# A selective-scan layer with its feed-forward neighbours: four-state drives from interleaved rows, diagonal matrices made by DMA, one more drive on GpSimd

## The chip, the cores and the metric

One core of a Trainium2 chip runs the whole program. The metric is the device time of one execution in microseconds (us). All data are 32-bit floats.

## The reference

The input is 32 sequences of 256 tokens with 128 channels. Four layers follow one another, each added to its input after a layer norm: linear attention, a feed-forward, a selective scan (Mamba), and the same feed-forward again. What matters here is the scan:

```
xc, z  = split(x @ W_in);   xc = silu(causal_conv4(xc))         # 256 inner channels
B      = (xc @ W_xproj)[..., 16:]                               # 16 values for each token
delta  = softplus(xc @ W_dt + b_dt);   dx = delta * xc
s[t]   = exp(delta[t] * A) * s[t-1] + dx[t] * B[t]              # 16 states for each channel
y[t]   = sum_n s[t, n] * B[t, n] + Dp * xc[t]
out    = (y * silu(z)) @ W_out
```

## The kernel before

Channels lie on the 128 partitions. A unit is two sequences, 512 columns (`UC`), so there are 16 units (`NU`), and the 256 inner channels are two halves h. Attention runs first, then `later_layers` joins the first feed-forward (`ffn1`), the scan over all units, and the second feed-forward (`ffn2`, whose first steps run beside the last unit).

In the scan a unit has 16 steps k (`NI`). Step k covers half h = k // 8 and the two states 2j and 2j+1 with j = k % 8, so one step handles 128 x 1024 values. For each step there is

- a drive, dx * B, by GpSimd (`drive`, L882, for the steps in `POOL_DRIVES`: 0, 1, 4, 5, 8, 9, 12) or by VectorE (L932, the other nine, out of a copy of dx in PSUM);
- two exponentials by ScalarE into a ring of three decay buffers (`exps`, L1319);
- two scans by VectorE (`scan`, L944), one for each state;
- a read-out. For 12 of the steps (`READS`) GpSimd multiplies the states by B (`read`, L888) and TensorE adds the result up (`total`, L1009). Steps 0 and 1, and 8 and 9, go another way: each two steps share a quad of state slots in which the four states of one token lie side by side. TensorE turns a quarter of the quad (`lift`, L1092), ScalarE copies it (`copy_lift`, L1311), and TensorE multiplies it by a diagonal matrix of B (`multiply`).

The rows B of a unit are stored to DRAM (L838) and spread from there over the 128 partitions in four loads of four rows (`spread_b`, L846; `b_all`, chunk c is rows 4c to 4c+3; steps 0, 1, 8 and 9 use chunk 0 and no other step does). The diagonal matrices come from four more loads (L850), and GpSimd then multiplies them by a mask, `mask_b` (L873).

The order on every engine is written by hand: each engine runs through units and steps in its own loop and meets the others at semaphores. On GpSimd `POOL_PLAN` says ahead of which read each drive stands: at k = 0 the drive of step 4, at 1 step 5, at 6 steps 8 and 9, at 8 step 12, at 14 steps 0 and 1 of the next unit. `mask_b` stands at k = 1, the layer norm's four small operations (`gpsimd_rstd`, L141 to L149) for the unit after next at k = 4, and `take_dx` (L866, dx of the next unit) at k = 11. A drive waits until its slot, used eight steps earlier, has been read out (`await_slot`). VectorE issues drive k + 2 just ahead of scan k, layer-norm statistics at k = 3, and `take_y` (L954) at k = 4 and 12. ScalarE puts its work for the next unit between the exponentials: `silu` at k = 2 with two table loads, `softplus_dt` at 5 and 7 (L1280 to L1285), `copy_delta` at 8 and 10 (L1291), `scalar_normalise` at 9. `turn_y` of the unit before, at k = 8 on TensorE, waits for the first `copy_delta`. SyncE issues all DMAs of `spread_b` in the order of its lines.

## Time and profile before

| What | us |
|---|---|
| median of 3 runs | 1231.8 (1228.54 to 1232.23) |
| profiled execution, own time | 1228.36 |
| its span | 1226.7 |
| VectorE busy | 1124.8 (92%) |
| GpSimd busy | 1101.9 (90%) |
| TensorE busy | 1023.7 (83%) |
| ScalarE busy | 870.4 (71%) |

The span runs from the first to the last recorded instruction, and the execution's own time is 1.7 us longer. Busy is the time in which an engine has an instruction in work. Two instructions of one engine can overlap in the records by up to 0.1 us, so the distance from one start to the next (the pitch) tells more of the cost of an instruction than its own duration. The chain that ended last in this execution is, by share of the span, 38% GpSimd, 13% "issue", 11% TensorE, 9% VectorE and 7% ScalarE. The attention and the first feed-forward take the first 350 us, the scan runs from there to about 1157 us, and the rest of the second feed-forward follows.

### The profile page before, as it was taken

The page shows a single profiled execution, that of the slowest core. Times are in us where ns is not written, and L with a number is a line of the kernel's source. Part 1 is how long each engine was busy: PE and PEld are TensorE (multiplying, and loading weights), DVE is VectorE, ACT ScalarE, POOL GpSimd, SP SyncE. Part 2 cuts the span into 40 slices and gives each one's busy share as a digit, 9 for nine tenths or more (in the row PEclk, how much of TensorE's full clock was granted, in tenths as well). Part 3 has the DMA queues.
Part 4 walks back from the last instruction along what each step waited for, and adds up shares of the span by engine and source line. Part 5 has one row for each costly group of instructions (what it writes and reads, how often), then busy time and mean ns, then how long its engine had stood idle before and what let it go on. Part 6 is the DMA issues. An engine that isn't in the chain of part 4 may idle for free.

```text
span 1226.7 us, 19899 instructions
## 1 busy us (share of the span) xinstructions
PE 1023.7 (83%) x6336; PEld 721.3 (59%) x6336; DVE 1124.8 (92%) x1644; ACT 870.4 (71%) x1571; POOL 1101.9 (90%) x803
## 2 busy tenths in 40 slices
PE   5999999958977987888878879888788887885798
PEld 3666666746644555565655646556556565563576
DVE  4999999978759999999999999999999999999978
ACT  3444444438668788788788887888878878875685
POOL 5888888859658999999999999999999999999886
PEclk9999999979999999999899999998999999988899
DMA  5000000000033123032130330312303213030012
GB/s 191 1 1 0 0 0 0 1 0 2 1 147 147 42 106 147 1 148 98 51 147 2 147 146 2 148 50 99 147 1 148 98 51 147 2 147 1 1 44 95
DMA packets 17911, 82.99 MB, mean 68 GB/s; under 512 B 3872, under 2 KB 4640, under 8 KB 9504
## 3 DMA queue, kind: packets, MB, share of 16 engines
q1 hardware_dynamic: 17824, 81.90, 16.9%
q8 instruction: 46, 0.75, 0.2%
q14 instruction: 41, 0.34, 0.1%
HBM read 77.17 MB, written 4.72 MB: 67 GB/s over the span
## 4 chain that ended last, share of the span: by engine, by line
POOL 38%; issue 13%; PE 11%; DVE 9%; ACT 7%; POOLq 0%; DVEq 0%; ACTq 0%
POOL mamba_states L888 19%; POOL mamba_states L882 13%; DVE mamba_states L944 5%; PE mamba_ps L1009 4%; ACT mamba_ps L1319 2%; POOL mamba_dx L866 2%; PE mamba_ps L1006 1%; PE mamba_ps L672 1%; POOL mamba_b_diag L873 1%; PE mamba_ps L667 1%; PE mamba_ps L656 1%; DVE mamba_states L932 1%; DVE ffn_stats L618 1%; POOL mamba_rstd L146 1%; DVE mamba_ps L611 1%
## 5 line engine op out<-in xcount | busy, mean ns | idle before, releaser
L944 DVE TENSOR_TENSOR_SCAN mamba_states<-mamba_ps,mamba_states 128x512 f32<-128x512 f32 x512 | 587.3, 1204 | 24.3 <-ACT mamba_ps L1319 21.5
L888 POOL TENSOR_TENSOR mamba_states<-mamba_states,mamba_b_all 128x1024 f32<-128x1024 f32 x192 | 451.4, 2370 | 13.1 <-DVE mamba_states L944 13.1
L1319 ACT ACTIVATE mamba_ps<-mamba_delta,mamba_a_neg 128x510 f32<-128x510 f32 x512 | 345.3, 687 | 96.9 <-DVE mamba_states L944 96.7
L882 POOL TENSOR_TENSOR mamba_states<-mamba_dx,mamba_b_all 128x1024 f32<-128x1024 f32 x112 | 264.5, 2383 | 0.1
L1009 PE MATMUL mamba_ps<-ident,mamba_states 128*128 128x128 f32 x1536 | 222.6, 294 | 19.1 <-POOL mamba_states L888 19.0
L1009 PEld LDWEIGHTS mamba_ps<-ident,mamba_states 128*128 128x128 f32 x1536 | 186.7, 151 | 80.7 <-issue 46.2
L932 DVE TENSOR_TENSOR mamba_states<-mamba_ps,mamba_b_all 128x1024 f32<-128x1024 f32 x144 | 173.2, 1203 | 5.8 <-issue 5.8
L394 PE MATMUL att_ps_sum<-att_kv,att_triangle 128*128 128x288 f32 x512 | 142.0, 410 | 18.8 <-POOL att_kv L264 18.0
L264 POOL TENSOR_TENSOR att_kv<-att_qk,att_v_one 128x1152 f32<-128x1152 f32 x64 | 137.7, 2172 | 8.9 <-DVE att_qk L307 7.6
L1006 PE MATMUL mamba_ps<-mamba_xt,conv_w 128*128 128x512 f32 x256 | 119.9, 601 | 5.8 <-ACT mamba_z_gate L1240 5.8
L394 PEld LDWEIGHTS att_ps_sum<-att_kv,att_triangle 128*128 128x128 f32 x512 | 91.1, 190 | 50.2 <-POOL att_kv L264 21.6
L1311 ACT COPY mamba_lifted_st<-mamba_ps 128x512 f32<-128x512 f32 x128 | 74.7, 584 | 53.6 <-PE mamba_ps L1092 53.6
L1092 PE MATMUL mamba_ps<-ident,mamba_states 128*128 128x128 f32 x512 | 79.6, 279 | 32.5 <-ACT mamba_lifted_st L1311 32.5
L325 DVE TENSOR_REDUCE att_num_den<-att_prod 128x144 f32<-128x1152 f32 x64 | 91.0, 1422 | 12.2 <-ACT att_prod L488 11.1
L316 DVE TENSOR_TENSOR att_prod<-att_ps_sum,att_qk 128x576 f32<-128x576 f32 x128 | 94.4, 738 | 4.8 <-PE att_ps_sum L394 4.8
L1092 PEld LDWEIGHTS mamba_ps<-ident,mamba_states 128*128 128x128 f32 x512 | 58.7, 142 | 61.9 <-issue 59.5
L1006 PEld LDWEIGHTS mamba_ps<-mamba_xt,conv_w 128*128 128x128 f32 x256 | 45.0, 190 | 48.0 <-issue 39.5
L1115 PE MATMUL mamba_ps<-ident,mamba_y_rows 128*128 128x128 f32 x128 | 23.2, 312 | 48.2 <-ACT mamba_delta L1291 48.2
L158 ACT ACTIVATE att_xn<-x_res,att_shift,att_rstd 128x128 f32 (+1 forms) x64 | 26.3, 482 | 49.9 <-POOL att_shift L149 49.9
L1006 PE MATMUL mamba_ps<-mamba_xc,w_dt 128*128 128x512 f32 x128 | 61.6, 605 | 0.0
L683 ACT ACTIVATE mamba_b_all<-x_res,ffn_shift,ffn_rstd 128x128 f32<-128x128 f32 x128 | 52.7, 485 | 12.0 <-POOL ffn_shift L596 12.0
L1009 PE MATMUL mamba_ps<-mamba_lifted_st,mamba_b_diag 128*32 128x128 f32 x1024 | 55.2, 288 | 1.7 <-ACT mamba_lifted_st L1311 1.4
(135 smaller groups left out, 1763.5 us busy)
## 6 DMA issues: line engine op xcount, KB each, us to landing
mamba_b_all<-b_rows SPq DMA_DIRECT2D x64, 1024.0 KB, 8.1
mamba_b_diag<-b_rows SPq DMA_DIRECT2D x64, 64.0 KB, 9.8
out_x<-x_res SPq DMA_DIRECT2D x16, 256.0 KB, 2.0
x_res<-in_x SPq DMA_DIRECT2D x1, 3584.0 KB, 13.6
x_res<-in_x SPq DMA_DIRECT2D x1, 512.0 KB, 3.9
conv_w<-in_conv_w SPq DMA_DIRECT2D x1, 512.0 KB, 4.5
b_rows<-mamba_b_t SPq DMA_DIRECT2D x16, 32.0 KB, 1.6
w_in<-in_W_in SPq DMA_DIRECT2D x1, 256.0 KB, 9.9
```

The costliest lines, as they stand in the source:

```text
L264: nc.gpsimd.tensor_tensor(kv[:, s, t], k.broadcast_to([P, H, HE, HD]), v.broadcast_to([P, H, HE, HD]), ALU.mult).then_inc(kv_ready, 1)
L316: nc.vector.tensor_tensor(out, sums, q.unsqueeze(3).broadcast_to([P, NBK, HB, HE, HD]), ALU.mult).then_inc(prod_ready, 1)
L325: nc.vector.tensor_reduce(num_den[:, t], prod[:, t, :, :, 0:HD + t], AX_X, ALU.add).then_inc(reduced, 1)
L394: op = nc.tensor.matmul(ps_sum[:, n % 2, b, 0:BC], triangle[:], kv[:, s, t, h:h + HB].rearrange("p h e d -> p (h e d)"), start=True, stop= ...
L882: nc.gpsimd.tensor_tensor(pair(k), dx[:, u % 2, h, :].unsqueeze(1).broadcast_to([P, GS, UC]), b_all[:, u % 2, GS * j:GS * (j + 1), :], ALU ...
L888: nc.gpsimd.tensor_tensor(states[:, k % NSC], states[:, k % NSC], b_all[:, u % 2, GS * j:GS * (j + 1), :], ALU.mult).then_inc(read_out, 1)
L932: nc.vector.tensor_tensor(pair(k), ps_dx.unsqueeze(1).broadcast_to([P, GS, UC]), b_all[:, u % 2, GS * j:GS * (j + 1), :], ALU.mult).then_i ...
L944: nc.vector.tensor_tensor_scan(flat, decay[:, n % ND].rearrange("p s t -> p (s t)"), flat, 0.0, ALU.mult, ALU.add).then_inc(scanned, 1)
L1006: return nc.tensor.matmul(out, lhsT, rhs, start=start, stop=stop)
L1009: return nc.tensor.matmul(out, lhsT, rhs, start=start, stop=stop, is_transpose=turned, skip_group_check=True)
L1092: op = nc.tensor.transpose(ps_st[:, b * P:(b + 1) * P], quad(k)[:, c0:c0 + P], consts["ident"][:])
L1319: nc.scalar.activation(decay[:, n % ND, :, 1:SEQ], seqs(delta[:, u % 2, h, :])[:, :, 1:SEQ], ACT.Exp, scale=a_neg[:, h, GS * j + g:GS * j ...
```

## The change

It has these parts.

1. From unit 1 on, the drives of steps 0 and 1, and of 8 and 9, are one GpSimd instruction over the whole quad (2048 values). For it the four rows of chunk 0 are stored a second time in DRAM with the four values of each token side by side (`quad_dram`), and chunk 0 is loaded from there. dx is repeated over the innermost four values. Unit 0 keeps the old form.
2. The drive of step 13 goes from VectorE to GpSimd (at k = 9), and the drives of the next unit's steps 0 and 1 stand at k = 13 and no longer at 14.
3. The mask is gone. A DRAM buffer is filled with zeros once, one DMA of 2048 single values writes the diagonals of a unit into it, and one load brings the matrix to SBUF.
4. Of the layer norm for the unit after next only the power stays on GpSimd (now at k = 5); the variance's epsilon and the shift are computed by VectorE (at k = 3 and 7).
5. The first `copy_delta` moves from k = 8 to 7, and `scalar_normalise` from 9 to 10.

```diff
+    def vector_var(self, dve, u):
+        dve.wait_ge(self.mean_ready, u + 1)
+        after(dve, self.rstd_ready, u)
+        self.nc.vector.tensor_scalar_add(self.var_eps[:], self.mean_var[:, :, 1], LN_EPS).then_inc(self.eps_ready, 1)
+    def gpsimd_inverse(self, pool, u):
+        pool.wait_ge(self.eps_ready, u + 1)
+        after(pool, self.xn_ready, u)
+        after(pool, self.shift_ready, u)
+        self.nc.gpsimd.tensor_tensor(self.rstd[:], self.var_eps[:], self.consts["neg_half"][:],
+                                     ALU.pow).then_inc(self.rstd_ready, 1)
+    def vector_shift(self, dve, u):
+        dve.wait_ge(self.rstd_ready, u + 1)
+        self.nc.vector.scalar_tensor_tensor(self.shift[:], self.mean_var[:, :, 0], -1.0, self.rstd[:], ALU.mult,
+                                            ALU.mult).then_inc(self.shift_ready, 1)
...
+    assert GROUPS == [0]
+    MIXED = (0, 8)
+    MIXED_CHUNKS = tuple(k // 2 for k in MIXED if k < NJ)
     READS = tuple(k for k in range(NI) if k not in QUAD_OF)
     NPR = len(READS)
-    POOL_DRIVES = (0, 1, 4, 5, 8, 9, 12)
-    POOL_PLAN = {0: (4,), 1: (5,), 6: (8, 9), 8: (12,), 14: (NI, NI + 1)}
+    POOL_DRIVES = (0, 1, 4, 5, 8, 9, 12, 13)
+    POOL_PLAN = {0: (4,), 1: (5,), 6: (8, 9,), 8: (12,), 9: (13,), 13: (NI, NI + 1,)}
...
-        b_diag = m.sb("b_diag", [P, 2, NG, UC])
+        b_diag = m.sb("b_diag", [P, 2, UC])
...
+            def load_chunk(u, c):
+                slot = b_all[:, u % 2, c * CN:(c + 1) * CN, :]
+                if u > 0 and c in MIXED_CHUNKS:
+                    sp.wait_ge(quad_stored[c], 16 * u)
+                    sp.dma_start(slot.rearrange("p r c -> p (r c)"),
+                                 quad_dram[u % 2, MIXED_CHUNKS.index(c)].partition_broadcast(P)).then_inc(
+                                     b_chunk[c], 16)
+                else:
+                    sp.dma_start(slot, b_dram[u % 2, c * CN:(c + 1) * CN, :].partition_broadcast(P)).then_inc(
+                        b_chunk[c], 16)
             def spread_b(u):
                 sp.wait_ge(b_t_ready, u + 1)
                 for c in range(CHUNKS):
                     after(sp, b_chunk[c], 16 * u)
-                after(sp, diag_loaded, 16 * QN * NG * u)
+                after(sp, diag_loaded, 16 * u)
                 sp.dma_start(b_dram[u % 2], b_t[:]).then_inc(b_saved, 16)
                 sp.wait_ge(b_saved, 16 * (u + 1))
+                if u > 0:
+                    for c in MIXED_CHUNKS:
+                        sp.dma_start(quad_dram[u % 2, MIXED_CHUNKS.index(c)].rearrange("(t r) -> r t", r=CN),
+                                     b_dram[u % 2, c * CN:(c + 1) * CN, :],
+                                     allow_slow_non_contiguous=True).then_inc(quad_stored[c], 16)
                 if u == 1:
                     sp.wait_ge(ffn1.x_ready, NU)
                 if u >= 2:
                     sp.wait_ge(read_out, reads_to(u - 2, NI - 1))
                     sp.wait_ge(multiplied, NQ * TU * (u - 1))
                 for c in range(CHUNKS):
-                    sp.dma_start(b_all[:, u % 2, c * CN:(c + 1) * CN, :],
-                                 b_dram[u % 2, c * CN:(c + 1) * CN, :].partition_broadcast(P)).then_inc(b_chunk[c], 16)
-                for i, g in enumerate(GROUPS):
-                    for r in range(QN):
-                        sp.dma_start(b_diag[r:P:QN, u % 2, i, :],
-                                     b_dram[u % 2, QN * g + r, :].partition_broadcast(TB)).then_inc(diag_loaded, 16)
+                    load_chunk(u, c)
+                diagonal = diag_dram[u % 2].rearrange("(l x) -> l x", l=TB)[:, 0:QN * UC]
+                sp.dma_start(diagonal.rearrange("l (r b t) -> l r b t", r=QN, t=TB)[:, :, :, 0],
+                             b_dram[u % 2, 0:QN, :].rearrange("r (b l) -> l r b", l=TB),
+                             allow_slow_non_contiguous=True).then_inc(diag_stored, 16)
+                sp.wait_ge(diag_stored, 16 * (u + 1))
+                sp.dma_start(b_diag[:, u % 2, :],
+                             diag_dram[u % 2, 0:P * UC].rearrange("(p c) -> p c", p=P)).then_inc(diag_loaded, 16)
+            sp.wait_ge(zeros_ready, 1)
+            for par in range(2):
+                sp.dma_start(diag_dram[par, 0:P * UC].rearrange("(p c) -> p c", p=P),
+                             b_diag[:, 0, :]).then_inc(zeros_stored, 16)
+            sp.wait_ge(zeros_stored, 32)
...
-            def mask_b(u):
-                pool.wait_ge(w_tap_ready, 1)
-                pool.wait_ge(diag_loaded, 16 * QN * NG * (u + 1))
-                for i in range(NG):
-                    nc.gpsimd.tensor_tensor(blocks(b_diag[:, u % 2, i, :]), blocks(b_diag[:, u % 2, i, :]),
-                                            same_t[:].unsqueeze(1).broadcast_to([P, UC // TB, TB]),
-                                            ALU.mult).then_inc(diag_ready, 1)
...
             def drive(u, k):
                 h, j = divmod(k, NJ)
+                c = GS * j // CN
                 pool.wait_ge(dx_ready, u + 1)
-                pool.wait_ge(b_chunk[GS * j // CN], 16 * (u + 1))
+                pool.wait_ge(b_chunk[c], 16 * (u + 1))
                 await_slot(pool, u, k)
-                nc.gpsimd.tensor_tensor(pair(k), dx[:, u % 2, h, :].unsqueeze(1).broadcast_to([P, GS, UC]),
-                                        b_all[:, u % 2, GS * j:GS * (j + 1), :], ALU.mult).then_inc(pool_driven, 1)
+                if k in MIXED and u > 0:
+                    rows = b_all[:, u % 2, c * CN:(c + 1) * CN, :].rearrange("p r c -> p (r c)")
+                    nc.gpsimd.tensor_tensor(quad(k).rearrange("p (t r) -> p t r", r=QN),
+                                            dx[:, u % 2, h, :].unsqueeze(2).broadcast_to([P, UC, QN]),
+                                            rows.rearrange("p (t r) -> p t r", r=QN),
+                                            ALU.mult).then_inc(pool_driven, 2)
+                elif k - 1 not in MIXED or u == 0:
+                    nc.gpsimd.tensor_tensor(pair(k), dx[:, u % 2, h, :].unsqueeze(1).broadcast_to([P, GS, UC]),
+                                            b_all[:, u % 2, GS * j:GS * (j + 1), :], ALU.mult).then_inc(pool_driven, 1)
...
+            nc.gpsimd.memset(b_diag[:, 0, :], 0.0)
             nc.gpsimd.memset(xt[:, :, 0:TAPS - 1], 0.0).then_inc(zeros_ready, 1)
             for i in ffn1.steps:
                 ffn1.gpsimd_step(pool, i)
-                if i == 11:
-                    front.gpsimd_rstd(pool, 0)
-                if i == 18:
-                    front.gpsimd_rstd(pool, 1)
+                if i == 10:
+                    front.gpsimd_inverse(pool, 0)
+                if i == 17:
+                    front.gpsimd_inverse(pool, 1)
...
-                    if k == 1:
-                        mask_b(u)
-                    if k == 4 and u + 2 < NU:
-                        front.gpsimd_rstd(pool, u + 2)
+                    if k == 5 and u + 2 < NU:
+                        front.gpsimd_inverse(pool, u + 2)
...
+                front.vector_var(dve, u)
...
+                if i == 12:
+                    front.vector_shift(dve, 0)
...
+                if i == 18:
+                    front.vector_shift(dve, 1)
...
+                    if k == 7 and u + 2 < NU:
+                        front.vector_shift(dve, u + 2)
...
-                pe.wait_ge(diag_ready, u * NG + i + 1)
+                pe.wait_ge(diag_loaded, 16 * (u + 1))
                 for b in range(QN):
                     c0 = t * P + b * TB
-                    op = add(ps_y[b * TB:(b + 1) * TB, t * P:(t + 1) * P], b_diag[:, u % 2, i, c0:c0 + TB],
+                    op = add(ps_y[b * TB:(b + 1) * TB, t * P:(t + 1) * P], b_diag[:, u % 2, c0:c0 + TB],
...
-                    if k == 8 and nxt:
+                    if k == 7 and nxt:
...
-                    if k == 9 and nxt2:
+                    if k == 10 and nxt2:
```

## Rows read from the trace of the kernel before

**Rows 1.** Timeline of VectorE, one unit: start us, duration us, instruction, [idle before].
```profile
704.85 1.20 DVE L932 TENSOR_TENSOR mamba_states<-mamba_ps,mamba_b_all 128x1024 f32<-128x1024 f32 x1
...
728.30 2.34 DVE L944 TENSOR_TENSOR_SCAN mamba_states<-mamba_ps,mamba_states 128x512 f32<-128x512 f32 x2 [1.26 <-ACT mamba_ps L1319]
...
731.67 2.33 DVE L944 TENSOR_TENSOR_SCAN mamba_states<-mamba_ps,mamba_states 128x512 f32<-128x512 f32 x2
...
739.51 1.20 DVE L932 TENSOR_TENSOR mamba_states<-mamba_ps,mamba_b_all 128x1024 f32<-128x1024 f32 x1
740.62 2.33 DVE L944 TENSOR_TENSOR_SCAN mamba_states<-mamba_ps,mamba_states 128x512 f32<-128x512 f32 x2
...
754.65 1.20 DVE L932 TENSOR_TENSOR mamba_states<-mamba_ps,mamba_b_all 128x1024 f32<-128x1024 f32 x1
```

**Rows 2.** The list of waits, whole span: us in total, times, longest us.
```profile
DVE mamba_states L944 <- ACT mamba_ps L1319: 21.5, 18, 1.3
...
POOL mamba_states L888 <- DVE mamba_states L944: 13.1, 23, 2.5
```

**Rows 3.** Timeline of GpSimd, the same unit.
```profile
716.87 1.26 POOL L873 TENSOR_TENSOR mamba_b_diag<-mamba_b_diag,mamba_same_t 128x512 f32<-128x512 f32 x1
718.10 4.67 POOL L888 TENSOR_TENSOR mamba_states<-mamba_states,mamba_b_all 128x1024 f32<-128x1024 f32 x2
722.73 0.19 POOL L141 TENSOR_TENSOR mamba_var_eps<-mamba_mean_var,eps 128x4 f32<-128x4 f32 x1
...
724.46 4.68 POOL L888 TENSOR_TENSOR mamba_states<-mamba_states,mamba_b_all 128x1024 f32<-128x1024 f32 x2
729.10 4.73 POOL L882 TENSOR_TENSOR mamba_states<-mamba_dx,mamba_b_all 128x1024 f32<-128x1024 f32 x2
...
750.35 2.35 POOL L888 TENSOR_TENSOR mamba_states<-mamba_states,mamba_b_all 128x1024 f32<-128x1024 f32 x1 [0.24 <-DVE mamba_states L944]
```

**Rows 4.** GpSimd's instructions by line and shape, whole span: busy us, mean ns.
```profile
L264 POOL TENSOR_TENSOR att_kv<-att_qk,att_v_one 128x1152 f32<-128x1152 f32 x64 | 137.7, 2172 | 8.9 <-DVE att_qk L307 7.6 <-issue 0.5
...
L591 POOL TENSOR_TENSOR mamba_b_all<-mamba_b_all 128x512 f32<-128x512 f32 x32 | 33.3, 1039 | 12.9 <-PE mamba_ps L656 12.9
...
L873 POOL TENSOR_TENSOR mamba_b_diag<-mamba_b_diag,mamba_same_t 128x512 f32<-128x512 f32 x16 | 20.4, 1276 | 0.0
...
L146 POOL TENSOR_TENSOR mamba_rstd<-mamba_var_eps,neg_half 128x4 f32<-128x4 f32 x16 | 16.1, 1007 | 2.2
L271 POOL TENSOR_TENSOR att_state<-att_total_q,att_same_head 128x144 f32<-128x144 f32 x32 | 15.7, 490 | 1.2 <-ACT att_total_q L483 1.0
```

**Rows 5.** VectorE's instructions by line and shape, 620 to 1100 us.
```profile
L133 DVE BATCH_NORM_AGGREGATE mamba_mean_var<-mamba_stats 128x2 f32<-128x6 f32 x32 | 3.0, 157 | 0.3
```

**Rows 6.** Timelines of TensorE and ScalarE, the same unit: last lifts, and `copy_delta`.
```profile
725.12 0.60 PE L1092 MATMUL mamba_ps<-ident,mamba_states 128*128 128x128 f32 x4
...
749.00 0.60 PE L1092 MATMUL mamba_ps<-ident,mamba_states 128*128 128x128 f32 x4
...
734.68 0.57 ACT L1291 COPY mamba_delta<-mamba_ps 128x512 f32<-128x512 f32 x1
```

**Rows 7.** SyncE's store of B's rows, then landing times of L838 and of L846.
```profile
722.35 0.32 SPq L838 DMA_DIRECT2D b_rows<-mamba_b_t  x1
...
DMA to landing us min/median/max: 1.6/1.6/2.6
...
DMA to landing us min/median/max: 4.2/8.1/12.2
```

**Rows 8.** DMA packets of 19 to 20, of 16 to 17 and of 720 to 723.5 us, with share.
```profile
DMA packets 47, 0.01 MB, mean 11 GB/s; under 512 B 45, under 2 KB 45, under 8 KB 47
q1 hardware_dynamic: 47, 0.01, 5.0%
...
q1 hardware_dynamic: 496, 0.30, 100.3%
...
q1 hardware_dynamic: 30, 0.03, 4.0%
```

More of the change, by code:

```diff
@@ L702, in scalar_step, with later_layers @@
                                  scale=0.5).then_inc(self.tanh_ready, 1)
-def later_layers(nc, layer, x_res, consts, ffn_w, weights, b_dram, out_dram):
+def later_layers(nc, layer, x_res, consts, ffn_w, weights, b_dram, quad_dram, diag_dram, out_dram):
     NI, NJ = 16, 8
@@ L783, in later_layers @@
             m.sem(n) for n in ("decay_ready", "pool_driven", "dve_driven", "scanned", "read_out", "summed"))
[L785 to L786 removed]
+        lifted, lift_copied, multiplied, zeros_stored, diag_stored, diag_loaded = (
+            m.sem(n) for n in ("lifted", "lift_copied", "multiplied", "zeros_stored", "diag_stored", "diag_loaded"))
         b_t_ready, b_saved = m.sem("b_t_ready"), m.sem("b_saved")
+        quad_stored = {c: m.sem(f"quad_stored{c}") for c in MIXED_CHUNKS}
         b_chunk = [m.sem(f"b_chunk{c}") for c in range(CHUNKS)]
@@ L1467, in hybrid_kernel @@
                         lambda sp: load_later_weights(sp, ffn_w, mamba_w, d))
-        later_layers(nc, "mamba", x_res, consts, ffn_w, mamba_w, d["b_rows"], d["out"])
+        later_layers(nc, "mamba", x_res, consts, ffn_w, mamba_w, d["b_rows"], d["b_quads"], d["b_diagonals"],
+                     d["out"])
 def kernel(**inputs):
```

11 lines of the change are left out of this document (2 added, 9 removed).

## The prediction

> **What bounds the kernel now.** I read the page first: VectorE is busy for 92% of the span and GpSimd for 90%, so either could be the bound, and the page alone can't say which. So I went to the timelines of the two engines over one unit of the scan. VectorE comes to the same drive (step 2 of a unit) at 704.85 and at 754.65 us [rows 1]: a unit takes 49.80 us. In it VectorE pauses once, 1.26 us ahead of scan 7, and waits there for an exponential of ScalarE. The list of waits shows that this is the rule: 21.5 us in 18 times, longest 1.3 [rows 2]. GpSimd in the same unit pauses for 0.24 us, ahead of read 13, and it waits there for VectorE's scan [rows 3], and the list has 13.1 us of that kind in the whole span [rows 2]. The reader is to see the direction: VectorE with its one pause sets the period of 49.80, and GpSimd follows with about 49.56 us of work, only 0.24 us short of being the bound itself. The chain of waits gives 38% to GpSimd, but with two engines this close it can run through either, so I don't rest on it. TensorE and ScalarE have pauses in each unit; they count only through that pause of 1.26 us.
>
> **The change part by part, per unit.**
>
> *VectorE.* The drive of step 13 goes. The pitch of a drive is 740.62 - 739.51 = 1.11 us [rows 1]. Two operations on four columns come: the nearest row is the aggregation with a mean of 157 ns, whose pitch is about 3.0/32 = 0.09 us [rows 5]. The one at k = 3 falls ahead of the pause for ScalarE and is absorbed by it; the one at k = 7 costs 0.1 (0 to 0.2). The pause itself is anchored in ScalarE's work at k = 2 to 6, which no part touches: I leave it at 1.26 (it could shrink by all of that or grow by some tenths). New period: 49.80 - 1.11 + 0.1 = 48.8 us.
>
> *GpSimd, sure parts.* The mask goes: 718.10 - 716.87 = 1.23 us. The four small layer-norm operations take 724.46 - 722.73 = 1.73 us together [rows 3], and the power that stays has a mean of 1.007 [rows 4]: 0.73 goes. One more drive comes, at the pitch of a read, (722.73 - 718.10)/2 = 2.32, or half of 4.73 as the two drives at 729.10 took [rows 3]: I take 2.33. Sum: 49.56 - 1.23 - 0.73 + 2.33 = 49.93 us. With this alone GpSimd would be the bound and nothing would be won.
>
> *GpSimd, the quad drive.* No row shows this form, and all hangs on it. Two drives cost 4.66 now. Two kinds of rows bound it. The products of separate, plain operands cost: mask 1.276 us for 512, and a read or drive some 2.37 for 1024, so 2.13 ns a value over a fixed 0.18. The same rate shows in the attention, away from the scans: 0.490 us for 144 values [rows 4], so it is not the scans beside it. But the attention's outer product, which repeats one operand over its innermost 8 values, takes 2.172 us for 1152, (2.172 - 0.18)/1152 = 1.73 ns a value, and the square of one tensor 1.039 for 512, 1.68 ns [rows 4]. The quad drive repeats dx over the innermost 4 and reads B without a gap, so its nearest row is the outer product: 0.18 + 2048 x 1.73 ns = 3.72 us. The other end is 0.18 + 2048 x 2.13 ns = 4.54 us. Runs of 4 are shorter than 8, so I allow up to 4.0 within my forecast. I take 3.75: each quad saves 0.91, two save 1.8 us, and GpSimd comes to 48.1 us a unit (48.6 at 4.0; 49.7 at 4.54).
>
> The Trainium skill speaks against this step: the page "GPSIMD Engine Reference", section "Instruction dispatch", says that a two-input body takes at most one operand a cycle off the one read port, so that about 2.5 cycles a value is a floor (2.6 measured, at 1.2 GHz). By that the quad is no cheaper than 2048 x 2.6 / 1.2 GHz = 4.4 us, an estimate, and the change would win nearly nothing. The outer product's row, 1.89 ns a value with everything in it, lies below the 2.17 ns of that floor, so the trace does not agree for a repeated operand; for two plain operands it does.
>
> *Does a quad come in time?* It releases both steps only at its end, 3.75 us after its start, where the first of two drives was out after 2.33. Now drives 8 and 9 start at 729.10 and scan 8 at 731.67 [rows 1, 3]. By the new order GpSimd reaches the quad 1.96 us earlier (mask and small operations), at 727.1, and ends at 730.9: before 731.67, with 0.8 us to spare. The lift that frees the slots is out by 725.7; for the other quad it is by 749.6, and that quad, ahead of read 13, starts about 750.2 [rows 3, 6]. Laid out against the new VectorE order, every read starts after its scan and no drive is late as long as GpSimd needs under 48.8 us. So VectorE stays the bound, at 48.8.
>
> *DMAs.* The mask's four loads go. The interleaving store writes 2048 single values; the loads of all chunks stand behind it in SyncE's order. B's store is issued at 722.35, lands in 1.6 us, and a load lands in 4.2 us at best [rows 7]. With 1.6 us for the new store's landing, chunk 0 is there at 729.8 + 512 x, if four rows mean four engines and x is an engine's time for one value. Its user, the quad of the next unit, starts at 750.2. So x may be up to 20.4 us / 512 = 40 ns. The packets of 19 to 20 us, nearly all under 512 B, took 5.0% of 16 engine-us over 47, 17 ns each; a mix with larger ones took 32; those around B's store, writes to DRAM among them, 4.0% of 56 over 30, 75 ns [rows 8]. I take 17 (8.7 us, hidden), as the smallest are nearest. With all 16 engines it is a quarter. The diagonals' store and load stand behind the loads and are needed a quarter of a unit after the quad, so they have over 10 us more: hidden by the same stretch, and if late TensorE's `multiply` and the next lift wait, which is D again. The zeros are stored in the first feed-forward: hidden.
>
> *ScalarE and TensorE.* The earlier `copy_delta` (0.5 us of pitch, 734.68 now [rows 6]) pushes the exponentials for scan 9 back by 0.5 us. VectorE has no pause from 728.30 on [rows 1], so they are ahead there: hidden by scans 7 and 8, and at worst all 0.5 a unit if that lead is smaller. It lets TensorE's `turn_y` go a microsecond earlier, which VectorE doesn't wait for. The later normalise stands among the exponentials for scans 11 and 12, where VectorE has no pause either, and feeds TensorE only: hidden by the same lead, 0 to 0.3.
>
> **Sum.** 15 units with quads win 1.0 us each. Unit 0 keeps the old form, GpSimd needs 49.9 there, and wins nothing. 1228.4 - 15 = 1213.4 on the profiled execution's scale; that execution ran 3.4 us under the median of the three. On the median's scale: 1231.8 - 15 = 1217. Own range 1210 to 1222: the pause shrunk by 0.45 a unit or grown by 0.3, the quad up to 4.0. A change within 0.3% (3.7 us) can't be told from none.
>
> **Rivals.**
>
> *B, the quad at the plain rate (4.5 us).* GpSimd becomes the bound at 49.7 to 49.9 us a unit: -0.1 to +0.1 x 16, so 1230 to 1234, and with the quad's late release (4.54 after 727.1 is 731.7, just at scan 8) up to 1236. For it: every product of the scan has this rate, and the skill's floor. Against: two rows of other forms. Center 1231. Chance 0.18.
>
> *C, the short runs of 4 cost more than they save.* If a change of row costs GpSimd 0.5 ns a value over the plain rate, a quad takes 5.6 us, a unit 51.8: + 2.0 x 15, 1262. Against it: runs of 8 in the outer product cost nothing visible. Chance 0.05.
>
> *D, the interleaving store is late (other side).* Place: chunk 0 behind 2048 single-value writes, the quad of the next unit behind it, and VectorE behind that. It decides from 40 ns a value on four engines: each ns above costs 0.51 us a unit, 7.7 in all. At 50 ns the time is 1217 + 77 = 1294; at 75 ns (18 us a unit) 1217 + 269 = 1486. For it: the 75 ns row has writes to DRAM in it, and no row has a write this small. Against: 17 and 32 ns. Chance 0.12. The skill, "DMA: Bandwidth & Descriptors", "Rules for kernel authors", says that such a pattern becomes one descriptor for each value; the packet count of the new profile will show it.
>
> *E, the gain is partly taken back:* VectorE has 0.3 to 0.7 us of new pauses a unit, from ScalarE at k = 7 or 10 or from drive 13, now GpSimd's. 1222 to 1228. Chance 0.12.
>
> **How the numbers follow.** Forecast A 0.53, center 1217. Faster by over 0.3%: A 0.53, E 0.10, B 0.01: 0.64. Slower: D 0.12, C 0.05, B 0.04: 0.21. Within: 0.15. The range 1208 to 1234 holds most of A (a pause that shrinks by half gives 1208), E and most of B: about 0.8.
>
> **What would show each step.** The quad's row: 128x2048 at 3.7 to 4.0 us (4.5: B; over 4.7: C). A unit of VectorE at 48.8 us with one pause of about 1.26 for ScalarE and no wait for GpSimd; GpSimd with pauses of 0.4 to 0.7 us a unit, all for VectorE's scans. VectorE's drives 128, no row of the mask. Chunk 0's load landing by 740 us in this unit's place; if GpSimd waits for a DMA, D. I am wrong if the quad's row is above 4.1 us, or if VectorE pauses for anything but ScalarE.

## The result, and the profile after

The changed kernel takes 1259.55 us (median of 4 runs, 1259.1 to 1260.6) where the kernel before takes 1231.17 (median of 4, 1228.54 to 1232.23). The ratio is 1.0235, 95% interval 1.0217 to 1.0253: 28.4 us slower, where I had forecast 15 us faster. 1259.55 lies far outside the range of 1208 to 1234.

The page of the changed kernel (its head, and the shares of the chain of waits):

```profile
span 1257.4 us, 19867 instructions
...
PE 1038.9 (83%) x6336; PEld 725.4 (58%) x6336; DVE 1161.4 (92%) x1659; ACT 874.1 (70%) x1571; POOL 1086.1 (86%) x726
...
DVE 38%; issue 15%; ACT 10%; PE 10%; POOL 2%; DMA 2%; DVEq 0%; ACTq 0%; SPq 0%; POOLq 0%
```

GpSimd's work shrank from 1101.9 to 1086.1 us, as intended. VectorE lost 16 drives and is yet busy for 1161.4 us, 36.6 more than before. The chain now leaves GpSimd almost out. So VectorE has new work. The waits:

```profile
POOL mamba_states L929 <- DVE mamba_states L984: 56.1, 21, 4.1
...
DVE mamba_states L984 <- ACT mamba_ps L1363: 15.1, 18, 1.9
```

GpSimd's waits for a scan of VectorE rose from 13.1 us to 56.1, the longest from 2.5 to 4.1 us, and VectorE's pause for ScalarE fell from 21.5 to 15.1 [rows 2]. VectorE waits for hardly anyone new: it is itself late. Its instructions by line and shape (busy us, mean ns) name the place:

```profile
L984 DVE TENSOR_TENSOR_SCAN mamba_states<-mamba_ps,mamba_states 128x512 f32<-128x512 f32 x512 | 584.5, 1196 | 16.4 <-ACT mamba_ps L1363 15.1 <-POOL mamba_states L918 0.7 <-POOL mamba_states L923 0.6
L972 DVE TENSOR_TENSOR mamba_states<-mamba_ps,mamba_b_all 128x1024 f32<-128x1024 f32 x128 | 153.3, 1198 | 5.8 <-ACT mamba_ps L1344 5.8
...
L156 DVE TENSOR_SCALAR mamba_var_eps<-mamba_mean_var 128x4 f32<-128x4 f32 x16 | 37.1, 2322 | 0.6
L169 DVE SCALAR_TENSOR_TENSOR mamba_shift<-mamba_mean_var,mamba_rstd 128x4 f32<-128x4 f32 x16 | 18.2, 1138 | 0.0
```

Scan and drive cost what they did. The epsilon, an addition on four columns (L156), takes 2.3 us in the mean, and the shift (L169) 1.1. I had set both together at 0.1 us beyond the pause. Their spread, from the view of one line (min/median/max ns, first and last start):

```profile
L156 DVE TENSOR_SCALAR mamba_var_eps<-mamba_mean_var x16: 170/3324/3370, 295.7 to 1046.7; 128x4 f32<-128x4 f32 x16
```

The 170 ns is the instruction's own price. The same instruction takes 3.3 us in the scan, twenty times that. What stands beside it is seen in one unit. VectorE's timeline (start, duration, instruction):

```profile
733.04 3.35 DVE L156 TENSOR_SCALAR mamba_var_eps<-mamba_mean_var 128x4 f32<-128x4 f32 x1
...
749.12 0.89 DVE L169 SCALAR_TENSOR_TENSOR mamba_shift<-mamba_mean_var,mamba_rstd 128x4 f32<-128x4 f32 x1
```

GpSimd's timeline of the same stretch:

```profile
731.68 4.68 POOL L929 TENSOR_TENSOR mamba_states<-mamba_states,mamba_b_all 128x1024 f32<-128x1024 f32 x2
740.43 2.36 POOL L929 TENSOR_TENSOR mamba_states<-mamba_states,mamba_b_all 128x1024 f32<-128x1024 f32 x1 [4.07 <-DVE mamba_states L984]
...
746.12 3.87 POOL L918 TENSOR_TENSOR mamba_states<-mamba_dx,mamba_b_all 128x2048 f32<-128x2048 f32 x1
749.94 4.71 POOL L929 TENSOR_TENSOR mamba_states<-mamba_states,mamba_b_all 128x1024 f32<-128x1024 f32 x2
```

The epsilon starts inside GpSimd's two reads and ends at 736.39; the second read ends at 731.68 + 4.68 = 736.36. The shift ends at 750.01, the quad drive beside it at 749.99. Both end with the GpSimd instruction they stood beside. GpSimd then lacks work: its next read needs scan 4, which stands behind the epsilon in VectorE's order. That is the idle time of 4.07 us.

The sum closes. In the scan, where 14 units have them, the epsilons cost 36.8 us and the shifts 17.9, 16 drives fewer give 16 x 1.11 = 17.8 back, and the pauses for ScalarE shrank by 21.5 - 15.1 = 6.4. That is +30.5 us; the spans differ by 1257.4 - 1226.7 = 30.7.

The Trainium skill, page "SBUF — State Buffer", section "Who interferes with whom", has the rule: a VectorE instruction with two SBUF inputs, or of a kind that can enter a two-port mode (`tensor_scalar` is one), shares GpSimd's ports, and whoever issues second blocks fully until the first is done. By that rule a small operation would wait for the rest of one GpSimd instruction, 2.4 or 3.9 us at most here. The rows agree that VectorE blocks, but the epsilon outlasts the first of its two reads (out by 734.0) and waits for the second as well. It isn't always so: in the scan 9 of the 14 epsilons stand through both reads and four end with the first of them (behind the fifth GpSimd was idle). All 14 shifts end with the one instruction that they met, though GpSimd's next one follows without a visible gap (the read behind the quad above starts at 749.94). How long such a wait lasts was the question of the experiments.

### The profile page after: what moved, and what is told of

Its sections match the earlier page's. It is cut to its first block, busy times and chain, and to the rows that moved or that the text cites. A ratio compares the mean times of both kernels' runs of the same rounds, so it can differ in the third digit from the quotient of the medians.

```text
span 1257.4 us, 19867 instructions
## 1 busy us (share of the span) xinstructions
PE 1038.9 (83%) x6336; PEld 725.4 (58%) x6336; DVE 1161.4 (92%) x1659; ACT 874.1 (70%) x1571; POOL 1086.1 (86%) x726
## 2 busy tenths in 40 slices
DMA packets 81235, 83.77 MB, mean 67 GB/s; under 512 B 66940, under 2 KB 67708, under 8 KB 72828
## 4 chain that ended last, share of the span: by engine, by line
DVE 38%; issue 15%; ACT 10%; PE 10%; POOL 2%; DMA 2%; DVEq 0%; ACTq 0%; SPq 0%; POOLq 0%
DVE mamba_states L984 27%; DVE mamba_states L972 6%; PE mamba_ps L1051 3%; PE mamba_ps L1054 2%; ACT mamba_ps L1363 2%; DMA b_quads<-b_rows 2%; ACT L1311 1%; PE mamba_ps L692 1%; PE mamba_ps L687 1%; PE mamba_ps L676 1%; ACT mamba_z_gate L1310 1%; DVE mamba_shift L169 1%; DVE ffn_stats L638 1%; ACT mamba_xc L1306 1%; ACT mamba_ps L1326 1%
## 5 line engine op out<-in xcount | busy, mean ns | idle before, releaser
L984 DVE TENSOR_TENSOR_SCAN mamba_states<-mamba_ps,mamba_states 128x512 f32<-128x512 f32 x512 | 584.5, 1196 | 16.4 <-ACT mamba_ps L1363 15.1
L929 POOL TENSOR_TENSOR mamba_states<-mamba_states,mamba_b_all 128x1024 f32<-128x1024 f32 x192 | 452.1, 2377 | 56.7 <-DVE mamba_states L984 56.1
L1054 PE MATMUL mamba_ps<-ident,mamba_states 128*128 128x128 f32 x1536 | 215.5, 288 | 12.6 <-POOL mamba_states L929 12.6
L1054 PEld LDWEIGHTS mamba_ps<-ident,mamba_states 128*128 128x128 f32 x1536 | 181.7, 148 | 69.4 <-issue 40.4
L923 POOL TENSOR_TENSOR mamba_states<-mamba_dx,mamba_b_all 128x1024 f32<-128x1024 f32 x68 | 159.7, 2376 | 0.1
L972 DVE TENSOR_TENSOR mamba_states<-mamba_ps,mamba_b_all 128x1024 f32<-128x1024 f32 x128 | 153.3, 1198 | 5.8 <-ACT mamba_ps L1344 5.8
L918 POOL TENSOR_TENSOR mamba_states<-mamba_dx,mamba_b_all 128x2048 f32<-128x2048 f32 x30 | 116.1, 3869 | 1.6 <-DMA mamba_b_all<-b_quads 0.9
L1137 PE MATMUL mamba_ps<-ident,mamba_states 128*128 128x128 f32 x512 | 79.6, 279 | 34.4 <-ACT mamba_lifted_st L1355 34.4
L1137 PEld LDWEIGHTS mamba_ps<-ident,mamba_states 128*128 128x128 f32 x512 | 58.9, 143 | 65.3 <-issue 54.0
L1051 PE MATMUL mamba_ps<-mamba_xc,w_dt 128*128 128x512 f32 x128 | 68.0, 658 | 0.0
```

Source lines behind the costliest of these rows:

```text
L918: nc.gpsimd.tensor_tensor(quad(k).rearrange("p (t r) -> p t r", r=QN), dx[:, u % 2, h, :].unsqueeze(2).broadcast_to([P, UC, QN]), rows.rea ...
L923: nc.gpsimd.tensor_tensor(pair(k), dx[:, u % 2, h, :].unsqueeze(1).broadcast_to([P, GS, UC]), b_all[:, u % 2, GS * j:GS * (j + 1), :], ALU ...
L929: nc.gpsimd.tensor_tensor(states[:, k % NSC], states[:, k % NSC], b_all[:, u % 2, GS * j:GS * (j + 1), :], ALU.mult).then_inc(read_out, 1)
L972: nc.vector.tensor_tensor(pair(k), ps_dx.unsqueeze(1).broadcast_to([P, GS, UC]), b_all[:, u % 2, GS * j:GS * (j + 1), :], ALU.mult).then_i ...
L984: nc.vector.tensor_tensor_scan(flat, decay[:, n % ND].rearrange("p s t -> p (s t)"), flat, 0.0, ALU.mult, ALU.add).then_inc(scanned, 1)
L1051: return nc.tensor.matmul(out, lhsT, rhs, start=start, stop=stop)
```

## The experiments

Each ratio is against the kernel before on the same chip, with its 95% interval. In the expectations P (path) is the theory that the two small operations on VectorE wait for GpSimd, and P' that they wait until GpSimd pauses; the other letters are the rivals, explained there.

**Part 4 undone in the changed kernel.** All four small operations are GpSimd's again, at k = 4.

```diff
-                    if k == 5 and u + 2 < NU:
-                        front.gpsimd_inverse(pool, u + 2)
+                    if k == 4 and u + 2 < NU:
+                        front.gpsimd_rstd(pool, u + 2)
...
-                front.vector_var(dve, u)
...
-                    if k == 7 and u + 2 < NU:
-                        front.vector_shift(dve, u + 2)
```

> The changed kernel with part 4 undone: epsilon and shift of the layer norm are back on GpSimd (at k = 4 with the power), all else as changed. Theory P (path): VectorE's two 4-column operations stand still until running GpSimd instructions end, 37.1 + 18.2 us in the changed kernel. Without them VectorE needs 49.8 - 1.1 = 48.7 us a unit and GpSimd 49.56 - 1.23 + 2.33 - 2 x 0.83 (the quad's measured pitch is 3.83) = 49.0: 1231 - 15 x 0.8 = 1219 us, 1214 to 1224. Theory D (DMA): the interleaving store and the diagonals' store with their late loads cost the time: it stays above 1250.

Measured: 1215.94 us, ratio 0.989 (0.9871 to 0.9909): 43.6 us less than the changed kernel by one part of five. The first theory holds. In its GpSimd timeline the same quad in two units following one another:

```profile
697.69 3.87 POOL L918 TENSOR_TENSOR mamba_states<-mamba_dx,mamba_b_all 128x2048 f32<-128x2048 f32 x1
...
746.58 3.91 POOL L918 TENSOR_TENSOR mamba_states<-mamba_dx,mamba_b_all 128x2048 f32<-128x2048 f32 x1
```

Its waits:

```profile
DVE mamba_states L984 <- ACT mamba_ps L1356: 22.5, 20, 1.4
...
POOL mamba_states L929 <- DVE mamba_states L984: 7.1, 6, 1.9
```

A unit takes 48.89 us where I had put 48.8, with VectorE's pauses for ScalarE as before [rows 2]. Together the other four parts reach the time that was forecast for the whole, and part 4 alone turns the sign.

**Part 4 alone, in the kernel before** (with the later `scalar_normalise`, k = 10).

```diff
-                    if k == 4 and u + 2 < NU:
-                        front.gpsimd_rstd(pool, u + 2)
+                    if k == 5 and u + 2 < NU:
+                        front.gpsimd_inverse(pool, u + 2)
...
+                    if k == 7 and u + 2 < NU:
+                        front.vector_shift(dve, u + 2)
```

> The kernel before with part 4 alone: epsilon at k = 3 and shift at k = 7 on VectorE, the power on GpSimd at k = 5, the normalise at k = 10. Theory P: the waits come here too, some 55 us, less up to 20 that the pauses for ScalarE absorb: 1231 + 35 to 50, so 1266 to 1281 us, with the epsilon's row at 2 to 3.4 us. Theory D: nothing of the DMAs is in it, 1229 to 1234.

Measured: 1348.76 us, ratio 1.0945 (1.0877 to 1.1012). The theory's direction is right and its size is not: the time lies 68 us above the upper end of the expectation, and the costly line is the shift, not the epsilon. VectorE's two lines:

```profile
L169 DVE SCALAR_TENSOR_TENSOR mamba_shift<-mamba_mean_var,mamba_rstd 128x4 f32<-128x4 f32 x16 | 116.3, 7268 | 0.0
...
L156 DVE TENSOR_SCALAR mamba_var_eps<-mamba_mean_var 128x4 f32<-128x4 f32 x16 | 17.1, 1072 | 0.6
```

The shift in VectorE's timeline of one unit:

```profile
729.68 9.40 DVE L169 SCALAR_TENSOR_TENSOR mamba_shift<-mamba_mean_var,mamba_rstd 128x4 f32<-128x4 f32 x1
```

And GpSimd's timeline beside it:

```profile
727.43 4.74 POOL L902 TENSOR_TENSOR mamba_states<-mamba_dx,mamba_b_all 128x1024 f32<-128x1024 f32 x2
732.09 4.67 POOL L908 TENSOR_TENSOR mamba_states<-mamba_states,mamba_b_all 128x1024 f32<-128x1024 f32 x2
736.69 2.37 POOL L902 TENSOR_TENSOR mamba_states<-mamba_dx,mamba_b_all 128x1024 f32<-128x1024 f32 x1
748.12 2.37 POOL L908 TENSOR_TENSOR mamba_states<-mamba_states,mamba_b_all 128x1024 f32<-128x1024 f32 x1 [9.07 <-DVE mamba_states L964]
```

The shift stands beside five GpSimd instructions and ends at 739.08, when the last of them ends (739.06) and GpSimd has run dry. So it goes in 12 of the 14 units. The price of such an operation isn't its own time, and it can be far more than the rest of one GpSimd instruction: here it is the rest of GpSimd's unbroken row of work.

It need not be. The epsilon in the same unit, in VectorE's timeline:

```profile
716.45 0.82 DVE L156 TENSOR_SCALAR mamba_var_eps<-mamba_mean_var 128x4 f32<-128x4 f32 x1
```

And GpSimd's timeline beside it, the mask and three reads:

```profile
715.96 1.28 POOL L893 TENSOR_TENSOR mamba_b_diag<-mamba_b_diag,mamba_same_t 128x512 f32<-128x512 f32 x1
717.18 7.02 POOL L908 TENSOR_TENSOR mamba_states<-mamba_states,mamba_b_all 128x1024 f32<-128x1024 f32 x3
```

The epsilon ends at 717.27, with the mask (717.24), though the reads stand right behind it. In 12 of the 14 units it is so; in one (start 423.44) it stands through the mask and two reads, 5.46 us. Every such wait of the two operations in the traces of this and the changed kernel ends when a GpSimd instruction ends. What decides which one, no run here settles.

**The same two operations, one column at a time.** Still VectorE's, but four instructions each.

```diff
-        self.nc.vector.tensor_scalar_add(self.var_eps[:], self.mean_var[:, :, 1], LN_EPS)...
+        for j in range(TU):
+            op = self.nc.vector.tensor_scalar_add(self.var_eps[:, j:j + 1], self.mean_var[:, j, 1:2], LN_EPS)
...
+            op = self.nc.vector.tensor_scalar(self.shift[:, j:j + 1], self.mean_var[:, j, 0:1],
+                                              self.rstd[:, j:j + 1], -1.0, ALU.mult, ALU.mult)
```

> The changed kernel, with epsilon and shift still on VectorE at their places behind the same semaphores, but each as four operations of one column (the shift with the reciprocal deviation as a pointer scalar). Theory P: a one-column operation with one SBUF tensor doesn't need the path that GpSimd holds, so eight operations of 0.06 to 0.15 us come in place of 2.3 + 1.1: VectorE 49.2, GpSimd 48.3 us a unit, 1231 - 15 x 0.6 = 1222 us, 1215 to 1227. Theory S (semaphores): the two operations wait for their inputs, which come from the statistics and from GpSimd's power: their first row is as long as now and the time stays at 1255 to 1262.

Measured: 1221.63 us, ratio 0.994 (0.9924 to 0.9957). VectorE's lines:

```profile
L172 DVE TENSOR_SCALAR mamba_shift<-mamba_mean_var,mamba_rstd 128x1 f32<-128x1 f32 x64 | 8.9, 200 | 0.0
...
L157 DVE TENSOR_SCALAR mamba_var_eps<-mamba_mean_var 128x1 f32<-128x1 f32 x64 | 5.4, 147 | 0.6
```

No block at all: 0.15 and 0.2 us an instruction, none of the 128 over 0.21, eight of them for less than one blocked epsilon. The first theory's time (1222) is met; still the kernel is 5.7 us slower than with both operations on GpSimd. So it isn't the place of the operation in VectorE's order, nor its wait for GpSimd's power, that costs; it is the form.

**Only the epsilon on VectorE** (four columns), the shift back on GpSimd behind the power.

```diff
+        self.nc.gpsimd.tensor_tensor(self.shift[:], self.neg_mean[:], self.rstd[:],
+                                     ALU.mult).then_inc(self.shift_ready, 1)
...
-                    if k == 7 and u + 2 < NU:
-                        front.vector_shift(dve, u + 2)
```

> The changed kernel with the shift (and the negated mean) back on GpSimd, the epsilon alone still on VectorE in one operation of four columns. Theory P: the shift's 18 us go and the epsilon's 37 stay, GpSimd has 0.3 us more a unit: 1259.5 - 16 to - 20, so 1240 to 1245 us. Theory S or D: 1255 to 1262.

Measured: 1260.91 us, ratio 1.0261 (1.0242 to 1.0281): the expectation missed by 16 us. I had subtracted the shift's 17.9 us and left the epsilon as it was. It didn't stay. VectorE's line:

```profile
L156 DVE TENSOR_SCALAR mamba_var_eps<-mamba_mean_var 128x4 f32<-128x4 f32 x16 | 47.2, 2948 | 0.6
```

It grew by 10.1 us (up to 4.9 us in one unit), and the pauses for ScalarE by 19.2 - 15.1 = 4.1. VectorE's pauses for the quad rose from 0.7 us to 3.1, too. Two blocks in one period don't add: without the shift's delay the epsilon meets another place in GpSimd's row of work. In six units it now starts 0.3 to 0.4 us behind the start of the two reads, where the held ones of the changed kernel start 1.4 us behind it, and stands 4.3 to 4.4 us. That this is the whole reason for the time is argued, not shown.

**A wait added on GpSimd, in the changed kernel.** GpSimd waits for the epsilon between the two reads, so that its row of work breaks there.

```diff
+                    if k == 3 and u + 2 < NU:
+                        pool.wait_ge(front.eps_ready, u + 3)
```

> The changed kernel with one wait more: GpSimd waits ahead of read 3 until VectorE's epsilon is done. Theory P' (GpSimd's instructions that stand back to back keep the path, and VectorE gets it when GpSimd pauses): the epsilon now waits for read 2 alone, 1.0 to 1.4 us and not up to 3.4: its 37 us fall to some 20, and the added wait makes the kernel faster: 1259.5 - 10 to - 18, so 1242 to 1250 us. Rival (each instruction of VectorE waits just for the one that is running): the epsilon takes as long as before, and the wait costs GpSimd some tenths a unit: 1259 to 1264 us.

Measured: 1234.21 us, ratio 1.0053 (1.0028 to 1.0077). An added wait on an engine that is busy for 86% makes the kernel 25 us faster, 8 us more than the best I expected of it. The epsilon in VectorE's timeline:

```profile
723.02 1.05 DVE L156 TENSOR_SCALAR mamba_var_eps<-mamba_mean_var 128x4 f32<-128x4 f32 x1
```

GpSimd's two reads beside it:

```profile
721.67 4.84 POOL L929 TENSOR_TENSOR mamba_states<-mamba_states,mamba_b_all 128x1024 f32<-128x1024 f32 x2
...
728.12 2.37 POOL L929 TENSOR_TENSOR mamba_states<-mamba_states,mamba_b_all 128x1024 f32<-128x1024 f32 x1 [1.60 <-DVE mamba_states L986]
```

The two reads now take 4.84 us instead of 4.68, a gap of 0.16 between them. In that gap, at 724.07, the epsilon gets through: 1.05 us, not 3.35. None of the 14 stands through both reads any more. Over the whole run the line is 15.7 us, mean 984 ns, where it was 37.1.

**The same break in the kernel before with part 4**, ahead of read 7, for the shift.

```diff
+                    if k == 7 and u + 2 < NU:
+                        pool.wait_ge(front.shift_ready, u + 3)
```

> e2 (the kernel before with part 4) with one wait more: GpSimd waits ahead of read 7 until VectorE's shift is done. In e2 the shift takes 9.4 us in nearly every unit, while GpSimd runs drives 8 and 9, reads 6 and 7 and drive 12 without a gap and then runs dry. Theory P' (VectorE gets the path when GpSimd pauses): the shift now ends with read 6, after 4.5 to 5 us, so its sum falls from 116 to some 65 us and the time from 1349 to 1280 to 1300 us. Rival (the shift waits for something that the wait doesn't move): 1349 or above.

Measured: 1295.01 us, ratio 1.0527 (1.0505 to 1.0548), 54 us less than without the wait and within the theory's range. The shift in VectorE's timeline:

```profile
759.91 4.82 DVE L169 SCALAR_TENSOR_TENSOR mamba_shift<-mamba_mean_var,mamba_rstd 128x4 f32<-128x4 f32 x1
```

GpSimd's timeline beside it:

```profile
757.70 4.72 POOL L902 TENSOR_TENSOR mamba_states<-mamba_dx,mamba_b_all 128x1024 f32<-128x1024 f32 x2
762.37 4.81 POOL L908 TENSOR_TENSOR mamba_states<-mamba_states,mamba_b_all 128x1024 f32<-128x1024 f32 x2
```

The shift ends at 764.73, at the end of the first read (762.37 + 2.35), where the wait stops GpSimd: 4.82 us instead of 9.40, through three instructions instead of five. Where such an operation would have stood through several GpSimd instructions, a pause of GpSimd ends the block earlier. That is shown twice now, on both kernels.

**The quads' worth:** part 4 undone, and the plain drives of before.

```diff
-                if k in MIXED and u > 0:
+                if False:
```

> e1 (layer norm on GpSimd) with the quad drives undone: two drives of 1024 values again, chunk 0 loaded plain, no interleaving store. Theory Q (a quad saves 0.83 us of GpSimd): GpSimd needs 49.0 + 1.66 = 50.6 us a unit and becomes the bound by far: 1216 + 15 x 1.7 = 1242 us, 1236 to 1246. Rival: VectorE with its pauses for ScalarE stays the bound at 48.8 and GpSimd's work is hidden: 1214 to 1220.

Measured: 1235.63 us, ratio 1.0045 (1.0033 to 1.0057), so the quads give 19.7 us, 1.3 in each of 15 units. I had expected 26 of them, and the time lies just under the range given; the rival, nothing, is out. GpSimd is busy for 1119.1 us here and for 1094.3 with quads. Its waits:

```profile
DVE mamba_states L984 <- ACT mamba_ps L1356: 46.7, 41, 2.5
...
POOL mamba_states L929 <- DVE mamba_states L984: 4.4, 3, 1.9
```

GpSimd waits for VectorE for 4.4 us in all, so it is close to being the bound, and its lateness comes back to VectorE by way of the slots and ScalarE: 46.7 us of pauses, 24.2 more than with quads.

**Drive 13's worth:** part 4 undone, drive 13 back on VectorE.

```diff
-    POOL_DRIVES = (0, 1, 4, 5, 8, 9, 12, 13)
+    POOL_DRIVES = (0, 1, 4, 5, 8, 9, 12)
```

> e1 with the drive of step 13 back on VectorE. Theory V (VectorE is the bound before and after): its unit is 49.8 us again and the whole gain of e1 is gone although GpSimd has 2.3 us less: 1216 + 16 x 1.0 = 1232 us, 1228 to 1234. Rival: GpSimd was the bound before, and with less work on it the time stays at 1216 or below.

Measured: 1229.39 us, ratio 0.9993 (0.9982 to 1.0004), as the first theory there has it. Its waits:

```profile
POOL mamba_states L929 <- DVE mamba_states L984: 49.0, 52, 2.8
```

GpSimd, relieved by quads and mask, waits for VectorE, 49.0 us in all. Parts 1 and 3 are worth nothing (within the interval) until a drive leaves VectorE.

**The mask's worth:** the mask back on GpSimd (beside the turned store of the next kernel).

```diff
+                    if k == 1:
+                        mask_b(u)
```

> e7 with the mask on GpSimd put back at k = 1 on top of the matrix made by DMA (a second masking changes no value; it is 1.23 us of GpSimd's work a unit, with TensorE waiting for it as before). GpSimd has about 48.8 us a unit in e7, VectorE as much. Theory B (both are at the bound): GpSimd comes to 50.1 and the time to 1214.6 + 14 to 19, so 1229 to 1234 us. Rival V (VectorE alone is the bound, GpSimd has room): 1214 to 1219.

Measured: 1232.34 us, ratio 1.002 (1.001 to 1.003), 17.7 us over the kernel without it, as the theory of a bound on GpSimd has it. Its waits:

```profile
DVE mamba_states L995 <- POOL mamba_states L927: 20.4, 14, 2.1
```

Now VectorE waits for a drive of GpSimd (the quad, 1.9 us in all without the mask): with the mask GpSimd is the bound.

**The interleaving store turned:** part 4 undone, and the same 2048 values written with the 512 tokens as the outer dimension, not the four rows.

```diff
-                        sp.dma_start(quad_dram[...].rearrange("(t r) -> r t", r=CN),
-                                     b_dram[u % 2, c * CN:(c + 1) * CN, :],
+                        sp.dma_start(quad_dram[...].rearrange("(t r) -> t r", r=CN),
+                                     b_dram[u % 2, c * CN:(c + 1) * CN, :].rearrange("r t -> t r"),
```

> e1 with the interleaving store's pattern turned: the 512 tokens are the outer dimension and the four rows the inner one, the same 2048 single values. In e1 the store takes 18.0 us from issue to the next load's issue and chunk 0 lands 2.8 us before its quad starts. If the four rows as outer dimension put it on four engines, the turned one spreads over all and takes some 6 us (4 to 9); the time stays at 1216 (1213 to 1218), as the store is hidden in e1. Rival: one value costs the same however it is spread, and the store stays at 18 us.

Measured: 1214.63 us, ratio 0.9871 (0.9846 to 0.9896), the same as with four rows outer. SyncE's timeline with four rows outer (part 4 undone), store and the load that waits for it:

```profile
720.07 0.62 SPq L872 DMA_DIRECT2D b_quads<-b_rows  x1
738.12 0.32 SPq L855 DMA_DIRECT2D mamba_b_all<-b_quads  x1
```

The DMA view of 720 to 738.2 us of that kernel:

```profile
q1 hardware_dynamic: 2052, 0.01, 29.1%
```

With the tokens outer, the DMA view of 719.5 to 733.3 us:

```profile
q1 hardware_dynamic: 2064, 0.01, 8.2%
...
b_quads<-b_rows SPq DMA_DIRECT2D x1, 8.0 KB, 13.7
```

The store takes 13.7 us instead of 18.0. Neither expectation (about 6 by sixteen engines, or 18 unchanged) holds. The packets themselves took 29.1% of 16 engines over 18.2 us with the rows outer, 41 ns each, and 8.2% over 13.8 us with the tokens outer, 8.8 ns each. So a packet became nearly five times cheaper and the store only a quarter shorter; why it lands so late stays open.

**Part 5's worth:** the same kernel with ScalarE's two old places.

```diff
-                    if k == 7 and nxt:
+                    if k == 8 and nxt:
...
-                    if k == 10 and nxt2:
+                    if k == 9 and nxt2:
```

> e7 with part 5 undone: the first copy_delta at k = 8 and the normalise at k = 9 again. If the two moves are hidden, as the prediction has it, the time stays at 1214.6 (1213 to 1217). Rival: the earlier copy_delta lets turn_y and the work behind it go sooner and is worth 0.3 us or more a unit: 1219 or above.

Measured: 1218.39 us, ratio 0.9898 (0.9878 to 0.9918) beside 0.9871 (0.9846 to 0.9896). The median lies 3.8 us higher, between the two expectations, and the intervals overlap: part 5 harms nothing and may give 0.2 us a unit. Not settled.

**What part 4 could have been:** the one-column epsilon on VectorE, the rest of the layer norm on GpSimd (with the turned store).

```diff
+        for j in range(TU):
+            op = self.nc.vector.tensor_scalar_add(self.var_eps[:, j:j + 1], self.mean_var[:, j, 1:2], LN_EPS)
...
+        self.nc.gpsimd.tensor_tensor(self.shift[:], self.neg_mean[:], self.rstd[:],
+                                     ALU.mult).then_inc(self.shift_ready, 1)
```

> e7 with the epsilon on VectorE in four one-column operations at k = 3, where VectorE's pause for ScalarE absorbs them, and the rest of the layer norm on GpSimd at k = 5. GpSimd loses one small operation (0.15 us a unit), VectorE's 0.3 us fall into the pause: 1214.6 - 0 to - 2.5, so 1212 to 1215 us. Rival: the operations shift the exponentials and cost their full 0.3 us a unit: 1217 to 1220.

Measured: 1210.85 us, ratio 0.9836 (0.9814 to 0.9859), a little under its expectation and the fastest of all: 20 us under the kernel before and 49 under the changed one. It is 3.8 us under the same kernel with all four small operations on GpSimd (the turned store above), but the two intervals overlap a little.

## Why the prediction was wrong

*What bounds the kernel:* right. The drive's move is worth 13.5 us because VectorE was the bound, and the mask's return costs 17.7 because GpSimd stood just behind it.

*VectorE, the drive:* 1.11 us a unit by its pitch; with drive 13 back the kernel is 13.5 us slower, 0.84 a unit.

*VectorE, the two small operations on four columns:* **this step failed.** "The nearest row is the aggregation with a mean of 157 ns" priced them as work, and their work is indeed 0.15 to 0.17 us, as the minimum of both lines shows (170 and 148 ns). I took the aggregation as nearest because it is small. Its row could not tell what matters. VectorE's two frequent instructions in the scan, drive and scan, each have one of their two operands in PSUM [rows 1], so by the rule of the Trainium skill's page "SBUF — State Buffer" neither they nor the aggregation with its one input share GpSimd's ports, and epsilon and shift are the first in a unit that do. (The runs agree as far as they go: the form decides; none of them moved an operand to PSUM.) In the scan of the trace of before no such operation stood beside GpSimd, so no row there bounded the wait.

A row ahead of the scan did give a warning, and I didn't look there. In the first feed-forward VectorE multiplies two weight tensors that both lie in SBUF (`conv_w`, L973). In VectorE's timeline of before, and then in GpSimd's (284 to 310 us):

```profile
297.93 0.75 DVE L973 TENSOR_TENSOR conv_w<-w_in,conv_w 128x256 f32<-128x256 f32 x2
```

```profile
298.06 0.68 POOL L149 TENSOR_TENSOR mamba_shift<-mamba_neg_mean,mamba_rstd 128x4 f32<-128x4 f32 x1
```

GpSimd's four-column product, 0.20 us at 724.30, takes 0.68 here and ends 0.06 us after VectorE's two (298.68). It is GpSimd that stands there; VectorE's four products of this line took 0.42 us each. In the changed kernel the same four meet GpSimd's work elsewhere and take up to 1.41 us.

So the bound on the small operations should have been open to the top, to the 3.9 us of a quad or more, and I closed it at 0.2. Measured: (36.8 + 17.9)/14 = 3.9 us in each unit that has them, against my 0.1. And I said of the epsilon that the pause for ScalarE absorbs it; the pauses shrank by 6.4/14 = 0.5 us a unit, of its 2.6.

*The signs of being wrong:* the two that I had named as such did not fire. The quad's row was under 4.1 us, and VectorE's pauses were nearly all for ScalarE. The loss stood in VectorE's busy time, where I had set no sign. Those of the unit did fire: 52.33 us from the quad at 693.79 to the one at 746.12 and not 48.8, and GpSimd's pauses at 56.1 us in all.

*The quad:* right. At 3.87 us it lies between the 3.75 taken and the 4.0 allowed, near the rate of the attention's outer product (1.73 ns a value [rows 4]), and rival B at 4.5 is out. GpSimd's line:

```profile
L918 POOL TENSOR_TENSOR mamba_states<-mamba_dx,mamba_b_all 128x2048 f32<-128x2048 f32 x30 | 116.1, 3869 | 1.6 <-DMA mamba_b_all<-b_quads 0.9 <-PE mamba_ps L1137 0.6
```

(3869 - 180)/2048 = 1.80 ns a value; the plain ones have 2.13. The Trainium skill's page "GPSIMD Engine Reference" has a floor of about 2.5 cycles a value for two inputs (section "Instruction dispatch") and 2.6 measured at 1.2 GHz (section "Elementwise — side-by-side cycle accounting"), an estimate of 4.3 to 4.4 us for this drive. For an operand repeated four times the trace doesn't agree: 3.87 us.

*DMAs:* hidden, as said, but by less than I thought. I took 17 ns a value on four engines, 8.7 us, and 40 ns as the point where it decides. The store took 18.0 us, 35 ns by that count, and 41 ns by the packets' share, as the rows were read. The row that I set aside (32 ns) was the nearer. Rival D came near: with part 4 undone chunk 0's load goes out at 738.12, 8.5 us ahead of the quad at 746.58, and these loads land in 5.8 us in the median, which leaves 2.7 us. The page of the changed kernel counts 81235 packets, that of the kernel before 17911: 63324 more, near the 31 x 2048 = 63488 single values of 15 interleaving and 16 diagonal stores.

*ScalarE:* no loss seen from its two moves, as said (part 5 undone: 3.8 us slower).

*Sum:* without part 4 the kernel has 1215.94 us; I had forecast 1217 for the whole. That the two agree to 1 us is in part luck: this kernel keeps 0.73 us a unit on GpSimd that the forecast had taken off, so that GpSimd has about 49.0 us a unit and not 48.1, level with VectorE. The working holds in the main for the four other parts, and the one term that I costed at a tenth of a microsecond outweighs them all. None of my rivals had it: each put the risk on the large new thing (the quad, its store), none on the small moved one.

## What to carry to other kernels

Before an instruction is moved to VectorE while GpSimd is busy, look at its form and where its operands are, not at its size: with two SBUF tensors, or as a `tensor_scalar` over several columns of SBUF, it can stand for the rest of GpSimd's running instruction and through several more that follow without a gap. Look in the whole trace for an instruction of that form, on either engine, that takes longer beside the other. A duration far over the instruction's minimum that ends exactly with another engine's instruction is the mark of it in the trace. Where it must be there, issue it one column at a time (1221.63 us here), or let GpSimd wait for it at a place of your choice (1234.21). Both beat the blocked form (1259.55); neither beat leaving the two operations on GpSimd (1215.94). Only the epsilon alone, one column at a time, came out lower (1210.85 beside 1214.63).

## What the runs showed of the hardware

- A four-column addition on VectorE took 0.17 us alone, 3.3 us beside two GpSimd reads, and a four-column product, 0.15 us alone, 9.4 us beside five instructions; a pause of 0.16 us on GpSimd was enough to let one in.
- Many hand-overs between two GpSimd instructions let it in without a visible pause: all 11 from a quad to a read that a shift met in the changed kernel, 12 of 13 from the mask to a read in the kernel before with part 4. Between reads it goes both ways (the epsilon at 422.22 us took 1.61 us and ended after the first of two reads). What tells these apart stays open.
- The block goes both ways: a four-column product of GpSimd took 0.68 us and not 0.20 beside two VectorE products of SBUF tensors.
- The same operations on one column took 0.147 and 0.200 us in the mean, in 64 instances each, and were never held.
- 2048 single values from DRAM to DRAM took 18.0 us with four rows as the outer dimension and 13.7 with 512 tokens, while their packets took 41 and 8.8 ns each.
